# Second edge stage of a graph kernel: rows added by a product with the identity, tile carries one step later, loads asked for earlier

### What is the reference?

```python
# x: output of the first layer
s, v = x[:, :32], x[:, 32:].reshape(-1, 32, 3)
xs, xv = s @ W_up0 / 32**0.5, einsum('nmc,mk->nkc', v, W_up1) / 32**0.5
ss, vv = xs[src], xv[src]                         # gathered rows
m0 = w[:, 0] * ss                                  # w: radial weights of each edge, an MLP of its length
m1 = w[:, 1][:, :, None] * ss[:, :, None] * Y1[:, None, :]
m2 = w[:, 2][:, :, None] * vv
m3 = w[:, 3] * (einsum('emc,ec->em', vv, Y1) / 3**0.5)
msg_s = segment_sum(concatenate([m0, m3], 1), dst, 50000)
msg_v = segment_sum(concatenate([m1, m2], 1), dst, 50000)
out = concatenate([msg_s @ W_out0 / 8, einsum('nmc,mk->nkc', msg_v, W_out1).reshape(-1, 96) / 8], 1) / 16
x = layernorm(x + out)
```

### Which lines change?

In the second edge stage the product with the output weights is preceded by a product of the identity with the arriving rows, accumulated in the same bank, so VectorE's addition goes and statistics and ScalarE read the bank itself. The up-projection is written to bank 0, where the transposes were. The carries move from lag 1 to lag 2, the output product from 2 to 3, the statistics from 2 to 3, the power, shift, normalization and store from 3 to 4. The radial weights are loaded one step earlier; the load of the arriving rows keeps its lag, while their use moves one step later.

```diff
--- before.py
+++ after.py
@@ -430,7 +430,7 @@
                                   + (" dst_in*16 S_st*32" if k == 0 else " S_in=dst_in*16"), E) for k in range(4)]
         s0 = signals("weighted=m0b logit=m1 nw1=ni*3 nw2=a2*3 cinv h_mm sq2 fg mv1 var1 rs1 xb y st2 mv2 var2 rs2 shift x", E)
         s0d = signals_by_buffer(f"xd_in*{16 * G} x_st*16 attr_in*16", E)
-        s1 = signals("redirect=gelu tr xt up rh m0b m1 vr vr01 vr012 m2 h_mm y st1 mv1 var1 rs1 shift x", E)
+        s1 = signals("redirect=gelu tr xt up rh m0b m1 vr vr01 vr012 m2 h_mm st1 mv1 var1 rs1 shift x", E)
         s1d = signals_by_buffer("w_in*16 x_in*16 x_st*16", E)
         s2 = signals("tr xt l_mm r_mm gelu rows_mm fg_mm sq2 mv1 var1 rs1 xb y st2 mv2 var2 rs2 ends=trs shift x", E)
         s2d = signals_by_buffer("x_in*16 x_st*16", E)
@@ -653,18 +653,18 @@
                 sp.dma_start(flat(bB[u]), radial_w[g]).then_inc(s1d["w_in"][u].sem, 16)
 
             def s1_x_load(g, u, use):
-                reuse(sp, s1["y"], g)
+                reuse(sp, s1["h_mm"], g)
                 sp.dma_start(flat(bC[u]), x1_slots[g]).then_inc(s1d["x_in"][u].sem, 16)
 
             def s1_step(at):
                 at(-2, idx_load(1))
                 at(0, S_load(1))
                 at(0, mask_load(1))
-                at(0, s1_w_load)
                 at(1, s1_x_load)
-                at(3, edge_store(s1["x"], x2_table, s1d["x_st"]))
-
-            pipeline(sp, s1_step, EDGE_GROUPS, 3, -2)
+                at(-1, s1_w_load)
+                at(4, edge_store(s1["x"], x2_table, s1d["x_st"]))
+
+            pipeline(sp, s1_step, EDGE_GROUPS, 4, -2)
             slots_done(sp, 1)
 
             def s2_load(g, u, use):
@@ -843,10 +843,10 @@
 
             def s1_step(at):
                 at(-1, gather_src(1, x1_table, s1["tr"]))
-                at(3, rsqrt(0, s1, 1, 1.0, LN_EPS))
+                at(4, rsqrt(0, s1, 1, 1.0, LN_EPS))
                 at(0, s1_redirect)
 
-            pipeline(pool, s1_step, EDGE_GROUPS, 3, -1)
+            pipeline(pool, s1_step, EDGE_GROUPS, 4, -1)
             slots_done(pool, 1)
 
             def s2_step(at):
@@ -1035,9 +1035,9 @@
 
             def s1_step(at):
                 at(0, copy_out(0, xt, s1["tr"], s1["xt"], s1["up"]))
-                at(3, x_of(0, s1, 1, 1, bF, bA2, s1d["x_st"]))
-
-            pipeline(act, s1_step, EDGE_GROUPS, 3)
+                at(4, x_of(0, s1, 1, 1, bF, [ps[u][1] for u in range(U)], s1d["x_st"]))
+
+            pipeline(act, s1_step, EDGE_GROUPS, 4)
             slots_done(act, 1)
 
 
@@ -1258,28 +1258,31 @@
 
             def s1_tr(g, u, use):
                 pe.wait_ge(*segd[1]["src_in"][u](16 * G * (use + 1)))
-                reuse(pe, s1["xt"], g)
+                reuse(pe, s1["m2"], g)
                 transposes(ps[u][0], wide[u]).then_inc(s1["tr"].sem, 1)
 
             def s1_up(g, u, use):
                 pe.wait_ge(*s1["xt"](g + 1))
-                reuse(pe, s1["y"], g)
-                rows_by(ps[u][1], xt[u], wup[:, :]).then_inc(s1["up"].sem, 1)
+                rows_by(ps[u][0], xt[u], wup[:, :]).then_inc(s1["up"].sem, 1)
 
             def s1_h(g, u, use):
+
                 pe.wait_ge(*seg[1]["sums"](SUMS[1] * (g + 1)))
+                pe.wait_ge(*s1d["x_in"][u](16 * (use + 1)))
+                reuse(pe, s1["x"], g)
                 for j in range(G):
-                    pe.matmul(ps[u][1][:, j, :], sums[0][u][:, j, :], wo[0][:, :], start=True, stop=False)
+                    pe.matmul(ps[u][1][:, j, :], ident[:, :], bC[u][:, j, :], start=True, stop=False)
+                    pe.matmul(ps[u][1][:, j, :], sums[0][u][:, j, :], wo[0][:, :], start=False, stop=False)
                     last = pe.matmul(ps[u][1][:, j, :], sums[1][u][:, j, :], wo[1][:, :], start=False, stop=True)
                 last.then_inc(s1["h_mm"].sem, 1)
 
             def s1_step(at):
-                at(2, s1_h)
+                at(3, s1_h)
                 at(0, s1_tr)
                 at(1, sum_runs(1, mid, [2, 3], s1["m2"], None))
                 at(0, s1_up)
 
-            pipeline(pe, s1_step, EDGE_GROUPS, 2)
+            pipeline(pe, s1_step, EDGE_GROUPS, 3)
             slots_done(pe, 1)
             pe.wait_ge(*su["g_sum"](2))
             pe.matmul(ps[1][3][0:1, 0, :], gate_ends[:, :], ident[:, :], start=True, stop=True).then_inc(su["g_sum_mm"].sem, 1)
@@ -1826,7 +1829,7 @@
 
             def s1_messages(g, u, use):
                 dve.tensor_copy(rh[u][:, :, :], rhat[:, tiles_of(g), :]).then_inc(s1["rh"].sem, 1)
-                wv, up, md = bB[u], ps[u][1], mid[u]
+                wv, up, md = bB[u], ps[u][0], mid[u]
                 unit = rh[u][:, :, :].unsqueeze(3).broadcast_to((P, G, 3, MUL))
                 dve.wait_ge(*s1["up"](g + 1))
                 dve.wait_ge(*s1d["w_in"][u](16 * (use + 1)))
@@ -1853,21 +1856,14 @@
                 dve.wait_ge(*s1["m1"](g + 1))
                 dve.tensor_tensor(md[:, :, MUL:2 * MUL], wv[:, :, 3 * MUL:4 * MUL], rq[u][:, :, :], ALU.mult).then_inc(s1["m2"].sem, 1)
 
-            def s1_y(g, u, use):
-                dve.wait_ge(*s1["h_mm"](g + 1))
-                dve.wait_ge(*s1d["x_in"][u](16 * (use + 1)))
-                reuse(dve, s1["x"], g)
-                dve.tensor_tensor(bA2[u][:, :, :], ps[u][1][:, :, :], bC[u][:, :, :], ALU.add).then_inc(s1["y"].sem, 1)
-
             def s1_step(at):
                 at(1, s1_messages)
-                at(2, s1_y)
-                at(2, statistics(0, bA2, s1, 1, s1["y"]))
-                at(3, shift(0, s1, 1))
-                at(2, aggregate(0, s1, 1))
-                at(1, carry(1, [2, 3], s1["h_mm"]))
-
-            pipeline(dve, s1_step, EDGE_GROUPS, 3)
+                at(2, carry(1, [2, 3], s1["h_mm"]))
+                at(4, shift(0, s1, 1))
+                at(3, statistics(0, bank(1), s1, 1, s1["h_mm"]))
+                at(3, aggregate(0, s1, 1))
+
+            pipeline(dve, s1_step, EDGE_GROUPS, 4)
 
             dve.wait_ge(*su["g_in"](16))
             dve.tensor_tensor_scan(run_gates[:, :], same[:, :], gate_part[:, :], 0.0, ALU.mult, ALU.add).then_inc(su["g_sum"].sem, 1)
```

### Where does the old version spend its time?

The page is one execution under the profiler, slowest core; times in us unless marked ns, Lnnn a source line. Parts: engine busy times, 40 slices in busy tenths (PEclk is TensorE's granted clock), DMA queues, the critical chain, the costliest instruction groups (busy, mean ns, idle before and its releaser), DMA issues. The chain is left out here.

```text
span 3314.3 us, 65247 instructions
## 1 busy us (share of the span) xinstructions
PE 2648.8 (80%) x13412; PEld 1820.1 (55%) x13412; DVE 2424.9 (73%) x9721; ACT 1616.8 (49%) x3588; POOL 2501.0 (75%) x3006
## 2 busy tenths in 40 slices
PE   4999999999977777777775777677765999999996
PEld 2666666666654444444445666555543666565563
DVE  6999999999976666666666999766665666666664
ACT  3788888888863333333332332234443444444443
POOL 7888888888867777777766777578885577677674
PEclk9999999999995555555557999899997999999998
DMA  4433334344335455555545777555554233333331
GB/s 104 144 143 141 138 136 142 143 143 143 140 111 151 146 148 153 147 156 153 150 129 158 198 196 198 154 144 153 153 147 113 75 85 82 85 91 86 87 93 36
DMA packets 426227, 438.92 MB, mean 132 GB/s; under 512 B 124619, under 2 KB 282304, under 8 KB 426175
## 3 DMA queue, kind: packets, MB, share of 16 engines
q1 hardware_dynamic: 379325, 354.03, 34.4%
q0 software_dynamic: 43968, 83.05, 10.0%
q10 hardware_dynamic: 2882, 1.28, 0.2%
HBM read 237.28 MB, written 208.53 MB: 135 GB/s over the span
## 5 line engine op out<-in xcount | busy, mean ns | idle before, releaser
L754 POOL TENSOR_TENSOR rstd<-vv,neg_half 128x4 f32<-128x4 f32 x539 | 562.6, 1044 | 45.0
L795 POOL DMA_INDIRECT bA<-x_table,idx x392 | 380.5, 971 | 136.1 <-issue 108.5
L1735 DVE SCALAR_TENSOR_TENSOR sums<-mask,sums,ps 128x128 f32<-128x128 bf16 x980 | 309.5, 345 | 160.1 <-PE ps L1207 144.5
L947 ACT ACTIVATE square<-ps 128x512 f32<-128x512 f32 x294 | 177.5, 604 | 412.5 <-PE ps L1234 291.9
L1233 PE MATMUL ps<-w_center,sums 128*128 128x128 f32 x392 | 154.4, 497 | 190.5 <-DVE sums L1735 190.5
L826 POOL DMA_INDIRECT out<-bF,scat x196 | 196.8, 1004 | 142.6 <-ACT bF L938 97.8
L1032 ACT COPY xt<-ps 128x512 f32<-128x512 f32 x196 | 113.8, 581 | 307.6 <-PE ps L1102 278.2
L795 POOL DMA_INDIRECT bW<-x_table,idx x196 | 190.7, 973 | 91.1 <-issue 44.6
L826 POOL DMA_INDIRECT x_table<-bW,scat x196 | 200.5, 1023 | 74.2 <-issue 58.8
L1583 DVE TENSOR_REDUCE mv<-square 128x4 f32<-128x512 f32 x294 | 197.3, 671 | 79.2 <-ACT square L947 79.2
L1233 PEld LDWEIGHTS ps<-w_center,sums 128*128 128x128 f32 x392 | 97.3, 308 | 279.0 <-issue 233.0
(11 more groups left out here) (315 smaller groups left out, 7841.8 us busy)
## 6 DMA issues: line engine op xcount, KB each, us to landing
x_table<-bF SPq DMA_DIRECT2D x196, 256.0 KB, 2.0
x_table<-bW SPq DMA_DIRECT2D x98, 264.0 KB, 2.3
bA<-in_x SPq DMA_DIRECT2D x98, 256.0 KB
x_table<-bD SPq DMA_DIRECT2D x98, 256.0 KB, 2.4
out<-bO SPq DMA_DIRECT2D x98, 256.0 KB, 2.1
mask<-goes_on_line SPq DMA_DIRECT2D x196, 128.0 KB, 3.7
bS<-same_run SPq DMA_DIRECT2D x98, 256.0 KB
bC<-x_table SPq DMA_DIRECT2D x98, 256.0 KB
```

The lines of the kernel that those rows point to most:

```text
L754: pool.tensor_tensor(rstd[n][u][:, 0, :], vv[n][u][:, 0, :], neg_half[:, 0:G], ALU.pow).then_inc(s[f"rs{m}"].sem, 1)
L795: pool.indirect_dma_start(out=buf[u][:, j, :], out_offset=None, in_=table_, in_offset=bass.IndirectOffsetOnAxis(ap=idx[u][:, col + j:col + ...
L947: act.activation(flat(target[u]), flat(ps[u][source]), ACT.Square).then_inc(done.sem, 1)
L1735: dve.scalar_tensor_tensor(sums[h][u][:, j, :], mask[u][:, j, :], before, ps[u][b][:, j, :], ALU.mult, ALU.add).then_inc(s["sums"].sem, 1)
```

### How fast was the old version?

| | before |
|---|---|
| time, median of 3 runs (lowest to highest) | 3321.51 us (3320.69 to 3324.27) |
| profiled execution, time | 3316.05 us |
| its span | 3314.3 us |
| mean granted TensorE clock | 0.864 |
| busy over the span: PE, DVE, ACT, POOL | 80%, 73%, 49%, 75% |
| 1900 to 2000 us, in the second edge stage: PE, DVE, ACT, POOL busy | 73.25, 90.96, 29.61, 73.54 us |
| granted clock there, DMA share | 1.00, 0.74 |

### What was predicted before the run?

The prediction took GpSimd to bound the second edge stage, at about 7.4 us a group. Its step shrinking by 0.13 us over 49 groups, 6.4 us, with nothing net from the drain, gave 3315 us, range 3306 to 3324.

### Faster or slower?

New time over old: 0.9973, so close to no change.

| | before | after |
|---|---|---|
| time, median (lowest to highest, 6 runs each) | 3321.1 us (3316.01 to 3324.27) | 3310.86 us (3307.99 to 3313.1) |
| ratio, 95% interval | | 0.9973 (0.9962 to 0.9985) |
| span of the profiled execution | 3314.3 us | 3309.2 us |
| second edge stage, its first gather to the next stage's first | 1756.89 to 2141.32: 384.4 us | 1760.04 to 2135.94: 375.9 us |
| 1900 to 2000 us: PE, DVE, ACT, POOL busy | 73.25, 90.96, 29.61, 73.54 us | 83.98, 83.85, 29.09, 72.73 us |

The change is faster, by 10.2 us between the medians. In the profiled executions the stage itself is 8.5 us shorter; it starts 3.2 us later in the one after, and the stages ahead of it are the same in both.

What follows compares the result with a forecast made beforehand.

Steps and rivals of the forecast that it cites:

- GpSimd sets the pace before the change, and VectorE is just behind it: Second edge stage: GpSimd's gathers, small operations and gaps fill about 7.4 us a group; VectorE's drain step is about 6.9 us.
- The gain ends at GpSimd's floor: Second edge stage: none of GpSimd's instructions is removed, so its own step limits the gain to 0.13 us a group.
- The size, 0.13 us a group: GpSimd's step: variance step 0.19 us instead of 0.29, plus a few gaps above 0.3 us; 6.4 us over 49 groups.
- VectorE loses 0.68 us of addition and 0.46 us of waiting: VectorE, per group: arriving rows' addition and the carry's wait for TensorE go; alone 1.1 us a group, 56 us in 49.
- The rival, the bank held until ScalarE has read it: TensorE's next work on the bank queues behind ScalarE; a step going from 7.4 to 7.7 us gives 3336 us; slower 0.12.
- The drain nets nothing: Stage's end, without gathers: one more step costs what the drain's shorter steps give back, so nothing net.

### Why was the prediction right in direction and range, and wrong about what set the pace?

The main cause of the gain: before the change VectorE and TensorE set the pace of the second edge stage, at 7.35 us a group; with the addition off VectorE and the carry a step later they need less, and GpSimd's own sequence, 7.15 us a group, takes over. The 0.20 us between the two, 48 times, are 9.6 us of the 10.2 us measured (3321.1 to 3310.86 us, ratio 0.9973). The predicted 3315 us, range 3306 to 3324, held in part by luck: that the gain ends at GpSimd's own step was right, but where it starts from was not.

**"GpSimd sets the pace before the change, and VectorE is just behind it": wrong.** This is the step that failed. With GpSimd's redirect issued ahead of its power in the kernel before, so that about 0.8 us of its step came free, the kernel took 3317.53 us against 3318.05 us (ratio 0.9997, 0.9987 to 1.0006), and its step stayed at 7.36 us. The prediction had added up GpSimd's busy time and gaps, found 7.4 us without a wait on another engine, and took that for its own need. The timeline of the kernel before shows what filled it (start, duration, instruction):

```profile
1851.26 0.19 POOL L752 TENSOR_SCALAR vv<-mv 128x4 f32<-128x4 f32 x1
...
1858.45 0.19 POOL L752 TENSOR_SCALAR vv<-mv 128x4 f32<-128x4 f32 x1
...
1886.99 0.55 DVE L1842 TENSOR_TENSOR mid<-mid,rh 128x384 f32<-128x384 f32 x1
...
1887.34 0.45 POOL L752 TENSOR_SCALAR vv<-mv 128x4 f32<-128x4 f32 x1
...
1887.46 0.28 DVE L1845 TENSOR_TENSOR rq<-vr 128x128 f32<-128x128 f32 x1
...
1894.75 0.38 POOL L752 TENSOR_SCALAR vv<-mv 128x4 f32<-128x4 f32 x1
...
1902.10 0.44 POOL L752 TENSOR_SCALAR vv<-mv 128x4 f32<-128x4 f32 x1
```

From 1851.26 to 1858.45 us GpSimd's step is 7.19 us, faster than VectorE's 7.35, so its variance step (L752) comes earlier and earlier against VectorE's products. Once it begins on one of them, L1842, it takes 0.37 to 0.46 us instead of 0.19. The shorter ones end 0.05 us after L1842, the longer ones 0.05 us after the product behind it, L1845 (1887.34 + 0.45 against 1887.46 + 0.28). From there GpSimd's steps are 7.41 and 7.35 us: it was held to VectorE's pace, and no wait on a semaphore shows it. The Trainium skill, SBUF — State Buffer, section SBUF: two separate sides, says that VectorE and GpSimd share a pair of SBUF ports as an exclusive lock, which a VectorE instruction with two SBUF inputs also takes against a GpSimd instruction that reads SBUF; whichever starts first holds it to its end. L1842 and L1845 read two SBUF tensors each, and the 0.45 us agrees.

The view that had the answer was the chain of waits over the stage, before the change, 1850 to 1950 us:

```profile
by line: PE ps L1207 28.9%; issue 20.7%; DVE sums L1735 17.2%; DVE vr L1839 7.7%; DVE mid L1842 6.6%; DVE mid L1854 4.2%; DVE rq L1850 4.2%; DVE rq L1845 2.8%; DVE rh L1828 1.6%; DVEq L1733 1.4%; DVE mid L1835 1.0%; DVE mid L1847 1.0%; DVEq
```

Its large shares are the tile sums, the carry and the messages; GpSimd is not among them.

The other half of the error is VectorE's step. The prediction took it from the drain, 6.9 us, and so put VectorE behind GpSimd. In the stage it was 7.21 and 7.54 us in turn. Much of the difference stands between the tile sums (L1207) and the carry (L1735), here in the stage and then in the drain:

```profile
1970.23 2.05 PE L1207 MATMUL ps<-bS,mid 128*128 128x128 f32 x16 [0.58 <-DVE mid L1854]
...
1972.60 2.16 DVE L1735 SCALAR_TENSOR_TENSOR sums<-mask,sums,ps 128x128 f32<-128x128 bf16 x8 [0.40 <-PE ps L1207]
...
2117.36 2.02 PE L1207 MATMUL ps<-bS,mid 128*128 128x128 f32 x16
...
2119.43 2.15 DVE L1735 SCALAR_TENSOR_TENSOR sums<-mask,sums,ps 128x128 f32<-128x128 bf16 x8 [0.17 <-PE ps L1207]
```

In the stage the carry starts 0.32 us after the tile sums end (1970.23 + 2.05), in the drain 0.05 us after them. The kernel runs groups 5 to 46 in a loop, where the delay is 0.30 to 0.41 us each time; groups 0 to 4, 47 and 48 are written out, and there it is 0.04 us. In the loop VectorE's queue has register instructions in this place (L1728, L367, L1733), of 0.04 to 0.06 us each; that they cause the delay fits, but no run tested it.

A pause that both kernels have shows who waited for whom. Once in the stage GpSimd stood still for 2.1 us between two gathers; the profile names no reason. The first line is of before the change, the second of after:

```profile
1959.40 0.94 POOL L795 DMA_INDIRECT bW<-x_table,idx  x1 [2.12 <-issue]
...
1957.42 0.94 POOL L795 DMA_INDIRECT bW<-x_table,idx  x1 [2.15 <-issue]
```

Before the change VectorE hardly noticed: its step there was 7.60 us (1960.27 to 1967.87), beside 7.54. After it two of its steps took 9.34 and 7.66 us (from 1955.31 us on), 2.7 us more than the usual pair of 7.51 and 6.81.

**"The gain ends at GpSimd's floor": right.** After the change VectorE's shift stands 19.0 us in 28 groups behind GpSimd's power, 0.68 us each. With the load of the gather's indices issued ahead of the store the changed kernel took 3306.79 us at nearly the same step (7.17 us), and its chain of waits held GpSimd alone. With that and GpSimd relieved by 0.8 us a step (its redirect issued ahead of its power) it took 3296.51 us, 0.9929 of before, at 6.94 us a step. Two limits lie close together there: with GpSimd relieved and the index load left behind the store the step was 7.07 us. What holds it at 6.94 us is open.

**The size, 0.13 us a group: too small, by the same error.** It counted the variance step's 0.1 us and a few long gaps. The variance step did fall from 288 to 193 ns, but that is a consequence. The gain is the distance from VectorE's pace to GpSimd's, 0.20 us, and the 6.4 us became 9.6.

**"VectorE loses 0.68 us of addition and 0.46 us of waiting": both went, but they do not add up.** Some 0.3 of the 0.46 us came after the tile sums had ended, as shown above. With the addition back on VectorE and the later lags kept the kernel took 3321.09 us (ratio 1.0009): VectorE waits only 0.15 us a step for others, but its own sequence fills nearly all of the 7.40 us. With the lags of before and the product with the identity kept it took 3335.73 us (ratio 1.0057): the addition had covered the tile sums, and the carry now waits 1.1 us for them, the statistics 0.44 us for the products. Only both together bring VectorE below GpSimd.

**The rival, the bank held until ScalarE has read it: seen, without a price.** In 200 us of the changed kernel TensorE waited 30.5 us for ScalarE, 1.2 us in each of 26 groups. VectorE waited for TensorE only once in that time, 0.9 us for an up-projection, so TensorE had the time.

**"The drain nets nothing": right.** From the last redirect to the next stage's first gather it took 27.7 us before (2113.6 to 2141.3) and 27.3 us after (2108.7 to 2135.9).

### What carries over to other kernels?

An engine without visible waits need not be the one that sets the pace: read its step where nothing disturbs it, compare that with the other engines' step, and look at the chain of waits over the stage itself. Take each step from the loop of the stage: the drain gave 6.9 us for VectorE, the loop 7.35. And where two limits are nearly equal, a chain names one of them; relieving each in turn shows both. When two engines need nearly the same time, here 7.15 and 7.35 us, work taken off the slower is worth the distance to the next, not what was taken off. Where an instruction fills the wait for another engine, taking it away and moving the wait have to go together: each alone gained nothing here, or lost.

### What did the runs show of the hardware?

Not expected: a small GpSimd instruction of 0.19 us took up to 0.46 us in the kernel before, and up to 0.65 us in that kernel with GpSimd's redirect ahead of its power, when it began on one of VectorE's message products of two SBUF tensors. Gathers that began on the same product took up to 1.34 us instead of 0.94. Both show as busy time, not as a wait. Where such an instruction began matters: all 21 variance steps that began on that product in the kernel before took 0.24 to 0.46 us, the 26 others 0.19 to 0.23.

VectorE's carry began 0.04 us after the tile sums' end in written-out code and 0.30 to 0.41 us after it in the loop. And a small index load of 4 KB took 3.1 to 4.0 us to land in this stage, long enough to become the next limit once GpSimd is relieved.
